# SyncE's step in the expert stage: results stored and reported first, rows asked for three pairs ahead instead of eight

### Which function is being tuned?

```python
xn = _layernorm(x)
x = x + attention(xn, mask=col <= row + 1, ...) + ffn(xn)

def ffn(x):                                       # E = 32 experts, K = 4 of them per token
    t = rmsnorm(x) * norm_scale
    vals, idx = top_k(t @ gate_w.T + gate_b, 4)
    combine = zeros.at[tokens, idx].add(softmax(vals))
    h1 = einsum('th,efh->tef', t, w1) + b1
    h = swiglu(h1)                                # minimum, clip, sigmoid
    return einsum('tef,ehf->th', h * combine, w2) + combine @ b2
```

### What does the change do?

`load_rows` no longer waits for the transposition of the pair that had its place in the ring. Each step of SyncE begins with the wait for the transposition of pair n, then stores and reports, and asks for rows at its end, those of pair n + 3 instead of n + 8. Only three pairs are asked for ahead of the loop, where eight were.

```diff
+LEAD = 3
...
                 sp.reg_alu(half_reg, need_reg[pair], 1, ALU.max)
-
-                upto(sp, xg_ps, n - NP + 1)
                 sp.wait_ge(dispatched, half_reg)
...
-            for n in range(NP):
+            for n in range(LEAD):
                 load_rows(n)
             sp.wait_ge(cleared, 16 * 4)
             for n in range(PAIRS):
-                if is_pair(n + NP):
-                    load_rows(n + NP)
+
+                sp.wait_ge(xg_ps, n + 1)
                 if n % 2 and n >= 5:
                     keep((n - 5) // 2)
                 if n % 2 and n >= 9:
                     landed((n - 9) // 2)
+                if is_pair(n + LEAD):
+                    load_rows(n + LEAD)
```

### What does the profiler show before the change?

One profiled execution on the slowest core, in us unless ns is written; L12 is line 12 of the kernel. 1 busy time (PEld: TensorE's weight loads), 2 busy tenths in 40 slices (PEclk: granted clock), 3 DMA queues, 4 the chain that ended last, 5 costly groups with the idle time before them and its releaser, 6 DMA issues. The chain is left out here.

```text
span 421.7 us, 9022 instructions
## 1 busy us (share of the span) xinstructions
PE 323.7 (77%) x2181; PEld 270.6 (64%) x2181; DVE 282.2 (67%) x1064; ACT 250.2 (59%) x657; POOL 261.1 (62%) x283
## 2 busy tenths in 40 slices
PE   4365934598791959396987779899989989989963
PEld 3254822487691959396877668747847847866853
DVE  5986578478681858464999997815555665665563
ACT  1659705987672848378787779765436445535520
POOL 4037677777777777772077777777777777770000
PEclk9865585999986898977999999999999999999995
DMA  5999996445543635354455574432112212121210
GB/s 164 414 397 407 402 309 178 138 132 175 154 149 108 194 114 180 107 171 135 140 160 163 139 187 134 130 91 55 53 52 56 52 50 58 51 79 43 67 50 25
DMA packets 72355, 61.81 MB, mean 147 GB/s; under 512 B 9169, under 2 KB 62834, under 8 KB 72050
## 3 DMA queue, kind: packets, MB, share of 16 engines
q1 hardware_dynamic: 61810, 43.42, 32.3%
q0 software_dynamic: 8192, 16.79, 13.6%
q10 hardware_dynamic: 2304, 1.05, 0.9%
HBM read 27.61 MB, written 33.62 MB: 145 GB/s over the span
## 5 line engine op out<-in xcount | busy, mean ns | idle before, releaser
L441 POOL DMA_INDIRECT slots<-tt,pos x128 | 127.6, 997 | 60.2 <-issue 36.0
L697 PE MATMUL big<-prob,probT 128*128 128x128 f32 x640 | 93.2, 292 | 34.6 <-issue 27.0
L697 PEld LDWEIGHTS big<-prob,probT 128*128 128x128 f32 x640 | 84.6, 206 | 38.4 <-issue 32.9
L460 POOL DMA_INDIRECT tt<-ys,back x64 | 67.7, 1058 | 37.7 <-issue 37.1
L1331 DVE TENSOR_SCALAR prob<-big,b_s 128x128 f32<-128x128 f32 x160 | 55.1, 344 | 27.8 <-PE big L697 24.1
L460 POOL DMA_INDIRECT fetched_s<-ys,back x64 | 61.4, 960 | 19.5 <-issue 18.9
L706 PE MATMUL mid<-w_s,probT 128*128 x320 | 56.9, 304 | 10.1 <-DVE probT L1341 9.1
L706 PEld LDWEIGHTS mid<-w_s,probT 128*128 128x128 f32 x320 | 44.9, 203 | 20.0 <-issue 18.9
L893 ACT COPY probT<-w_s 128x256 f32 x160 | 55.9, 398 | 0.0
L1333 DVE TENSOR_SCALAR prob<-big,b_s 128x128 f32<-128x128 f32 x160 | 54.6, 341 | 0.2
L899 ACT COPY ye<-mid 128x256 f32<-128x256 f32 x80 | 29.7, 371 | 32.1 <-SPq L357 25.4
(11 more groups left out here) (198 smaller groups left out, 473.4 us busy)
## 6 DMA issues: line engine op xcount, KB each, us to landing
ys<-fetched_s SPq DMA_DIRECT2D x4, 2560.0 KB, 24.4
xg<-slots SPq DMA_DIRECT2D x160, 64.0 KB, 1.9
ys<-ye SPq DMA_DIRECT2D x40, 256.0 KB
w_s<-w SPq DMA_DIRECT2D x1, 4096.0 KB, 14.5
xs<-x SPq DMA_DIRECT2D x4, 512.0 KB, 5.0
w_s<-w SPq DMA_DIRECT2D x1, 2048.0 KB, 18.9
slots<-tt,pos POOLq DMA_INDIRECT x128, 4.7
out<-xs SPq DMA_DIRECT2D x8, 256.0 KB, 2.3
```

The costliest lines, as they stand in the source:

```text
L441: pool.indirect_dma_start(slots, bass.IndirectOffsetOnAxis(pos[:, n:n + 1], 0), tt[:, n // K, :], None).then_inc(scattered[h], 16)
L460: pool.indirect_dma_start(fetched_row(4 * i + j), None, ys, bass.IndirectOffsetOnAxis(back[:, n:n + 1], 0))\
L697: last = pe.matmul(big[:, n % 2, at:at + P], wx[:, n % 2, i, P * w:P * w + P], xgT[:, n % 2, P * i:P * i + P], start=True, stop=True)
```

### How fast was the old version?

| | us |
|---|---|
| median of 3 runs | 423.13 (421.57 to 423.87) |
| the profiled execution: its own time | 424.15 |
| the profiled execution: its span | 421.7 |
| busy of the span: TensorE matmul / VectorE / GpSimd / ScalarE | 323.7 / 282.2 / 261.1 / 250.2 |
| first transposition of expert rows | 76.4 |
| last result copied into `ye` | 274.5 |

### Did it help?

Faster: a run takes 0.62% less time than it did.

The changed kernel takes 420.28 us (median of 20 runs, 417.44 to 425.0) against 423.02 us (20 runs, 420.66 to 424.35): a ratio of 0.9938, 95% interval 0.9916 to 0.996. It is faster by about 2.6 us, where 9 were forecast.

The account below looks back on a forecast made before the run. GpSimd's scatters pace the expert stage to about 195 us, with SyncE's wait holding compute that has rows. Ending up to 10 us earlier, less 1 us for the shorter lead, gave 414 us, 410 to 420 in 8 of 10 cases.

Parts of the forecast that it names:

- What the kernel gained, and by what: Expert stage: SyncE's early wait for scatter reports holds stores and slot reports, so ScalarE stands 25.4 us; the change frees them.
- The gain up to the last report: Expert stage to about 195 us: rows then hold compute; pair 50 transposed at about 197 us, stage ends up to 10 us earlier.
- the step of 16 us: Expert stage: pair 42 is released at 174.59 us and eight pairs more take 16 us, so compute reaches pair 50 in time.
- The cost of the shorter lead: SyncE's loop: 1 us off, as 1.9 us landing, one 0.42 us store and 1.0 us issue leave little of 5.9 us.
- The rival of the forecast: After the last report TensorE waits about 1 us per pair, 34 us lost, about 447 us; half, 430 us; slower overall 0.09.

### Why was the prediction right in kind and wrong in size?

The forecast was a sum: up to 10 us won by the time of the last scatter report, 1 us lost by the shorter lead, 9 us in all. The kernel gained 2.6 us. The main cause: with rows asked for only three pairs ahead, ScalarE no longer stood idle behind SyncE's wait for scatter reports, which won 8.1 us in the profiled executions, but then rows came late, since SyncE reads plan numbers into registers ahead of them, which cost 3.9 us there. By the ratios, three variants of the change in which no row was late behind the last report (five pairs ahead, rows asked for ahead of the store, plan numbers read earlier) gained 5.5 us, so there the gain is the term that missed by more.

**What the kernel gained, and by what: right.** The forecast said that SyncE, by asking for rows eight pairs ahead, sat in the wait for scatter reports while stores and the reports of free places in `ye` stood behind it, so that ScalarE waited for a place although rows were there. With the change ScalarE's 25.4 us of this wait are gone, and after the scatter report at about 174.6 us, in both traces, pair 42 is transposed 8.3 us earlier. It is the shorter lead that wins, not the order: with the lead alone shortened, rows still asked for first, the kernel took 418.21 us (0.9869 of before); with the order alone changed, eight pairs ahead, it took 421.03 us (0.9963), and ScalarE still waited 21.3 us. The forecast had put it as taking the stores out from behind the wait, and did not say which half of the change does that.

**The gain up to the last report: the first step that failed.** It was put at up to 10 us: the rows would hold the compute until the last report, near 195 us, the compute would reach pair 50 in time because eight pairs take 16 us, and pair 50 would be transposed at 197 us instead of just before 207.53. Pair 50 was transposed at 198.2 us instead of 206.3: 8.1 us. Reading "before" from a load that follows the transposition cost 1.2 us. So did the step of 16 us: these pairs took 21.1 us (177.1 to 198.2), and 21.7 to 21.8 us in the three variants without late rows. So pair 50's rows, asked for at 194.14 us, had no one waiting for them: behind pair 42 it was the compute that held the stage, not the rows, and the last report, which in the kernel before held back pair 51, held back no load any more. One reason is on ScalarE's timeline of the kernel after (start us, us, what): in these pairs lie the exponentials for the routing weights, with a table load on either side.

```profile
181.93 1.28 ACT L925 ACT_TABLE_LOAD   x1
...
183.23 0.31 ACT L925 ACTIVATE dlt<-dlt 128x128 f32<-128x128 f32 x1
...
183.44 1.04 ACT L926 ACTIVATE lg<-lg 128x1024 f32<-128x1024 f32 x1
...
184.50 1.28 ACT L883 ACT_TABLE_LOAD   x1
```

That is 3.9 us in which no pair moves on ScalarE. A second reason may be TensorE's granted clock, which was 0.84 in these 21.1 us and at its lower level, 1.2 GHz, from 185.7 to 192.5 us, right behind the exponentials (before them it was at the upper one, 2.4 GHz, from 172.0 us on). With the order alone changed the clock was 0.91 there and the same pairs, with the same exponentials among them, took 19.6 us; no run changes the clock alone. A pair's mean time from a quiet stretch does not hold where another task is laid between the pairs.

**The cost of the shorter lead: the second step that failed.** It was put at 1 us, on the argument that landing, a store and the issue leave little of three pairs' 5.9 us. It measured 3.9 us: from pair 50 to the last copy the changed kernel needs 72.1 us, the kernel before 68.2. The sum is 8.1 - 3.9 = 4.2 us in the profiled executions, and 2.6 us by the ratio. What the sum left out are SyncE's three loads of plan numbers into registers, 1.9 us together, once for every eight pairs, which now stand between the wait for results and the next rows. Eight pairs ahead no pair was late for them; three pairs ahead pairs 56, 64 and 72, in front of which they stand, were late by 1.36, 1.42 and 2.10 us. That is shown: with these loads moved behind the rows of the pair before, where SyncE would else be waiting, and nothing else changed, TensorE waited for no row after 190 us and the kernel took 417.74 us (0.9868, 0.9831 to 0.9904). With five pairs ahead in place of three it took 417.39 us (0.9869, 0.9841 to 0.9898), and with the rows asked for ahead of the store 418.21 us (0.9869), both again without a late row there. Against the change's own 0.9938 each is 0.7% less, about 2.9 us of 423; by the quotients of the medians it is 0.35 to 0.55%, 1.5 to 2.3 us. So none of the wait for results, the plan loads and the short lead is a cost alone; the three together are. Of the 3.9 us, 0.8 lie behind the transposition of pair 72, where TensorE's granted clock falls to 0.50 for 3.4 us right after the 2.10 us wait; from pair 50 to the last copy it is 0.98 in the changed kernel and 1.00 in the other five. What the lower clock costs by itself was not tried, nor was the landing of pair 72's rows, 3.8 us after their second load, made shorter.

**The rival of the forecast** was a wait of about 1 us in each of 34 pairs. The loop was not that tight: it waited at 4 of them, for 5.2 us in all.

**What stays open.** With five pairs ahead the kernel is 5.5 us faster by the ratio (1.31% of 422.43), while its stage ends 7.7 us earlier in the profiled executions (266.8 against 274.5). Most of the difference is the choice of executions: that of before lies 1.1 us above its median, and that with five pairs ahead, 416.76 us, is the fastest of its four, 0.6 us below theirs. The row load of pair 42 that a report releases goes out between 173.0 and 176.5 us in the six traces, which shifts single executions by as much; why was not tried.

### What carries over to other kernels?

In an in-order queue, the wait on a slow producer should be met as late as the consumer allows, since everything behind it stops too; but when the lead is cut, add up all that stands in one turn of that queue, its rarest turn included, and not only the transfers that the profile lists. Work that comes once in eight turns, such as reading a table into registers, belongs behind the issue that someone waits for. Here a middle lead, five pairs, took the gain of the short one at none of its cost.

### What did the runs show of the hardware?

SyncE's load of eight plan numbers from SBUF into registers took 0.52 to 0.99 us in the loops of the kernels before and after, and 0.52 to 0.61 us where it was moved to SyncE's idle time (0.80 to 1.24 us for the first one of a run, over the six traces). The view of SyncE's issues does not list these loads: they show there only as a longer gap between a store and the next rows, 2.70 us instead of 0.72. The Trainium skill, on its page "DMA: Bandwidth & Descriptors", section "Latency and other measured facts", gives a floor of about 600 ns for a `tensor_load`, the name these loads have in the trace; the shortest here, 0.52 us, lies below it.

In the kernel before a row load landed 1.9 us after it was issued in the median and 2.4 us at most; the trace gives the landing of 20 of the 160 loads. At the late pairs of the changed kernel the transposition began 1.9 to 4.1 us after the second load of its pair had been issued, 2.7 to 3.8 us at the four after 195 us; what lengthens it there was not tried. A lead reckoned from the median landing was short by 1.9 us at pair 72.
